# Two Chebyshev graph layers: the norm and weight products ahead of the adjacency blocks, and one block's low part on another engine

### What does this kernel compute?

```python
def _scaled_laplacian(adj):
    A = adj * (1.0 - jnp.eye(n, dtype=adj.dtype))
    deg = A.sum(axis=1)
    safe = jnp.where(deg > 0, deg, 1.0)
    dinv = jnp.where(deg > 0, 1.0 / jnp.sqrt(safe), 0.0)
    return -(dinv[:, None] * A * dinv[None, :])
...
h = relu(layernorm(x));  T1 = L @ h;  T2 = 2 * L @ T1 - h
x = x + h @ Ws[0] + T1 @ Ws[1] + T2 @ Ws[2] + bias
h = relu(layernorm(x));  x_k = adj^k @ h, k = 1, 2, 3, for two equal adjacencies
x = x + sum of x_k @ W1[k]
```

### What was edited?

Layer norm, its transposes and more of the fp32 weight products are issued ahead of the Gram products of the blocks after block 0; the second half of the transposes is evicted by VectorE instead of ScalarE. The filler matmuls after the first 16 are gone. The Gram product of the weights gets its own place after block 1. The degree of block 7 is computed from the fp32 block by fp32 matmuls with ones, so that it needs no scale; its scale and high part are made after the degrees, and its low part on GpSimd in two instructions. Blocks 6 and 7 load their second half first, and block 6 makes its high part in two pieces. The weight preparation of the second layer on GpSimd no longer waits for the first pass's Zl, and two of the four copies of the state products leave PSUM before the split of G.

```diff
-BATCHES = ((0,), (1,), (2,), (3,), (4,), (5,), (6,), (7, 8))
+DIRECT = 7
+POOLED = 7
+WEIGHTS = 8
+ORDER = (0, 1, WEIGHTS, 2, 3, 4, 5, 6, 7)
...
+            def pooled_lo(r):
+
+                pool.wait_ge(adj_landed[r], 16)
+                pool.wait_ge(scaled, place(r) + 1)
...
+                nc.gpsimd.tensor_scalar(A32s[:, :, :], A32[:, r, :, :], scale[:, r:r + 1], 1.0, ALU.mult,
+                                        ALU.mult).then_inc(pool_scaled, 1)
+                pool.wait_ge(pool_scaled, r - POOLED + 1)
                 pool.wait_ge(at_hi, r + 1)
...
+                nc.gpsimd.tensor_tensor(ATl[:, r, :, :], A32s[:, :, :], ATh[:, r, :, :],
+                                        ALU.subtract).then_inc(at_lo_pool, 1)
...
             deviation(0, slice(0, M))
-            adjacency_hi(0)
-            normalise(0, x_in, range(3, 6))
-            adjacency_hi(1)
+            normalise(0, x_in, (3, 5, 6, 7))
             transposed(0, psW[2])
-            adjacency_hi(2)
-            normalise(0, x_in, range(6, 7))
-            adjacency_hi(3)
-            normalise(0, x_in, range(7, M))
-            adjacency_hi(4)
-            transposed(1, psW[3])
+            for r in range(5):
+                adjacency_hi(r)
+            g_to_sbuf(0)
             adjacency_hi(5)
+            g_to_sbuf(1)
             adjacency_hi(6)
+            hw_to_sbuf(0)
+            hw_to_sbuf(1)
+            act.wait_ge(root_in_ready, 2)
+            nc.scalar.activation(root[:, :], root_in[:, :], ACT.Sqrt).then_inc(root_ready, 1)
             adjacency_hi(7)
-            g_to_sbuf(0)
-            g_to_sbuf(1)
-            last_diagonal_hi()
-            act.wait_ge(root_in_ready, 1)
-            nc.scalar.activation(root[:, :], root_in[:, :], ACT.Sqrt).then_inc(root_ready, 1)
             act.wait_ge(z_scale, 1)
             for k in range(M):
                 act.wait_ge(g_copied, k // Q + 1)
                 split_hi(0, k, G[:, k, :], zw0[:, k:k + 1])
-            for i in range(Q):
-                hw_to_sbuf(i)
+            hw_to_sbuf(2)
+            hw_to_sbuf(3)
...
+            def direct_tiles(r, ks, first=False):
+
+                for k in ks:
+                    nc.tensor.matmul(deg_ps[:, r:r + 1], A32[:, r, k, :], ones_32[:, :],
+                                     start=(first and k == ks[0]), stop=False)
...
             keep_clock_up(psW[0], 16)
             adjacency_gram(0)
-            keep_clock_up(psW[0], 2)
-            batch_total(0)
-            keep_clock_up(psW[0], 4)
-            adjacency_gram(1)
-            keep_clock_up(psW[0], 3)
-            batch_total(1)
             pe.wait_ge(xn_first, 1)
             pe.wait_ge(xn_act, 1)
             norm_transposes(0, psW[2])
-            keep_clock_up(psW[0], 1)
-            adjacency_gram(2)
-            keep_clock_up(psW[0], 2)
-            batch_total(2)
-            keep_clock_up(psW[0], 2)
+            block_total(0)
+            pe.wait_ge(xn_second, 1)
+            pe.wait_ge(xn_act, 4)
+            norm_transposes(1, psW[3])
             pe.wait_ge(w0_ready, 2)
             first_products(0)
+            first_products(1)
+            adjacency_gram(1)
+            gram_free(WEIGHTS)
+            gram_of([wcat[0][:, i, :] for i in range(NB[0])], gram_ps(WEIGHTS)).then_inc(gram, 1)
+            first_products(2)
+            block_total(1)
+            block_total(WEIGHTS)
+            first_products(3)
...
             split_degrees(6)
-            second_product(3).then_inc(hw_done, 1)
-            split_degrees(7)
-            second_product(4)
-            second_product(5).then_inc(hw_done, 1)
+            block_total(7)
+            pe.wait_ge(scaled, 8)
+            second_product(6)
             pe.wait_ge(f_col, 1)
             nc.tensor.matmul(f_ps, ones_bf[:, :], squares_bf[:, 1:2, 1], start=True, stop=True).then_inc(f_sum, 1)
-            second_product(6)
+            second_product(7).then_inc(hw_done, 1)
 
             for t in (0, 1):
                 product(0, t, [0])
-            second_product(7).then_inc(hw_done, 1)
             for k in range(1, M):
...
+            dve.wait_ge(consts, 8)
             norm_factors(0, slice(0, M))
             dve.wait_ge(ln_shift, 1)
             normalise(x_in, range(0, 3), xn_first)
...
+            normalise(x_in, range(4, 5), xn_second)
+            block_maximum(0)
+            block_scale(0)
+            transposed_second()
+            block_maximum(1)
+            block_maximum(WEIGHTS)
+            block_scale(1)
+            block_scale(WEIGHTS)
             adjacency_lo_head(0)
...
             nc.vector.tensor_reduce(squares[:, 1:2], rinv[:, :], AX.X, ALU.max).then_inc(f_col, 1)
+            block_scale(7)
             dve.wait_ge(root_ready, 1)
```

More of the change, by code:

```diff
@@ L66, in build @@
         AZl = sb("AZl", [P, M, P], F16)
-        A32z = sb("A32z", [P, P])
+        A32z = sb("A32z", [P, M - DIRECT, P])
+        A32s = sb("A32s", [P, M, P])
         x_in = sb("x_in", [P, M, F])
@@ L133, in build @@
         deg_ps = psY[0][:, 0:M]
-        total_ps = psY[1][:, 0:M + 1]
-        f_ps = psY[1][:, M + 1:M + 2]
+        GRAM_BANKS = (psY[1], psT[1]) * 4 + (psW[0],)
+        f_ps = psY[0][:, M:M + 1]
         b_ps = psT[1][:, 0:P]
@@ L175, in y_tile, with place, gram_ps, total_ps @@
             return Y_BANKS[t][:, 0:F]
[L177 to L183, removed]
+        def place(r):
+            return ORDER.index(r)
+        def gram_ps(r):
+            return GRAM_BANKS[place(r)][:, 0:P]
+        def total_ps(r):
+            return GRAM_BANKS[place(r)][:, P:P + 1]
         def y_count(p, t):
@@ L212, in _ @@
             for r in (M - 2, M - 1):
-                for a in range(2):
+                for a in (1, 0):
                     sp.dma_start(A32[:, r, a * Q:(a + 1) * Q, :].rearrange("p k i -> p (k i)"),
-                                 adj_t[r][:, a * Q:(a + 1) * Q, :].rearrange("p k i -> p (k i)")).then_inc((adj_half[r - M + 2], adj_landed[r])[a], 16)
+                                 adj_t[r][:, a * Q:(a + 1) * Q, :].rearrange("p k i -> p (k i)")).then_inc((adj_landed[r], adj_half[r - M + 2])[a], 16)
             sp.dma_start(wcat[1][:, :, :], w1).then_inc(w1_landed, 16)
@@ L235, in zero_hi, with zero_direct @@
             def zero_hi(r):
-                pool.wait_ge(at_hi, r + 1)
+                if r == M - 2:
+                    pool.wait_ge(at_hi_head, 1)
+                else:
+                    pool.wait_ge(at_hi, r + 1)
                 zero_diagonal(AZh[:, r, :], ATh[:, r, r, :], zd_hi)
             def zero_lo(r):
-                pool.wait_ge(at_lo_head, r + 1)
+                if r < POOLED:
+                    pool.wait_ge(at_lo_head, r + 1)
+                else:
+                    pool.wait_ge(at_lo_pool, r - POOLED + 1)
                 zero_diagonal(AZl[:, r, :], ATl[:, r, r, :], zd_lo)
+            def zero_direct(r):
+                if r >= M - 2:
+                    pool.wait_ge(adj_half[r - M + 2], 16)
+                else:
+                    pool.wait_ge(adj_landed[r], 16)
+                zero_diagonal(A32z[:, r - DIRECT, :], A32[:, r, r, :], zeroed)
+            def pooled_lo(r):
+                pool.wait_ge(adj_landed[r], 16)
+                pool.wait_ge(scaled, place(r) + 1)
+                if r > POOLED:
+                    pool.wait_ge(at_lo_pool, r - POOLED)
+                nc.gpsimd.tensor_scalar(A32s[:, :, :], A32[:, r, :, :], scale[:, r:r + 1], 1.0, ALU.mult,
+                                        ALU.mult).then_inc(pool_scaled, 1)
+                pool.wait_ge(pool_scaled, r - POOLED + 1)
+                pool.wait_ge(at_hi, r + 1)
+                nc.gpsimd.tensor_tensor(ATl[:, r, :, :], A32s[:, :, :], ATh[:, r, :, :],
+                                        ALU.subtract).then_inc(at_lo_pool, 1)
             pool.wait_ge(w0_landed, 16)
@@ L246, in _ @@
             nc.gpsimd.tensor_scalar(wcat[0][:, 0, :], wcat[0][:, 0, :], 2.0, 1.0, ALU.mult, ALU.mult).then_inc(w0_ready, 1)
-            for r in range(M - 1):
+            for r in range(5):
                 zero_hi(r)
-                if r == M - 3:
-                    pool.wait_ge(adj_landed[M - 1], 16)
-                    zero_diagonal(A32z[:, :], A32[:, M - 1, M - 1, :], zeroed)
                 zero_lo(r)
-            pool.wait_ge(z_lo, M)
+            zero_hi(5)
+            zero_direct(7)
+            zero_lo(5)
+            zero_hi(6)
+            zero_lo(6)
             pool.wait_ge(w1_landed, 16)
@@ L258, in _ @@
                 nc.gpsimd.tensor_tensor(wcat[1][:, k, :], wcat[1][:, k, :], wcat[1][:, k + 4, :], ALU.add).then_inc(w1_ready, 1)
+            zero_hi(7)
+            pooled_lo(7)
+            zero_lo(7)
             pool.wait_ge(bias_landed, 16)
@@ L291, in adjacency_hi @@
             def adjacency_hi(r):
+                if r >= M - 2:
+                    act.wait_ge(adj_half[r - M + 2], 16)
                 act.wait_ge(adj_landed[r], 16)
```

(164 more changed lines are left out.)

53 lines of the change are left out of this document (19 added, 34 removed).

### Where does the old version spend its time?

How to read it: one execution, slowest core, us unless ns; L and a number is a source line. 1 busy time by engine, 2 the same in 40 slices (tenths; PEclk the granted TensorE clock), 3 DMA queues, 4 the chain that set the end, 5 groups by cost and what they waited for, 6 DMA issues and landing times.

```text
span 93.4 us, 3108 instructions; the slowest of 8 cores (92.1 to 93.4 us)
## 1 busy us (share of the span) xinstructions
PE 86.1 (92%) x1272; PEld 73.7 (79%) x1272; DVE 57.3 (61%) x228; ACT 40.0 (43%) x84; POOL 21.0 (23%) x52
## 2 busy tenths in 40 slices
PE   0798889899996999999999999999999999999990
PEld 0232456888873999999999849868999999999990
DVE  2006888999977956798989856413496095504211
ACT  4200298997745920164102279489264063300000
POOL 3000314447500399840002008124000000000000
PEclk9999999999999999999999999999999999999999
DMA  0929999981000000000000000000000000000331
GB/s 2 252 114 341 321 323 310 336 300 42 7 0 0 0 7 0 0 11 0 0 11 0 0 0 11 0 0 0 7 0 0 7 0 0 7 0 0 88 90 54
DMA packets 3326, 6.16 MB, mean 66 GB/s; under 512 B 368, under 2 KB 1648, under 8 KB 3312
## 3 DMA queue, kind: packets, MB, share of 16 engines
q1 hardware_dynamic: 3168, 5.70, 20.8%
q10 hardware_dynamic: 144, 0.26, 0.7%
HBM read 5.44 MB, written 0.52 MB: 64 GB/s over the span
## 4 chain that ended last, share of the span: by engine, by line
PE 70%; DVE 16%; DMA 8%; ACT 2%; issue 1%; DVEq 0%; ACTq 0%
DVE ATl L777 9%; PE psW L532 9%; PE psW L535 8%; PE psW L533 8%; DMA x_in<-in_x_dram 8%; PE psT L535 5%; PE psT L533 5%; PE psT L532 5%; PE psY L532 4%; PE psY L535 4%; PE psY L533 4%; DVE bn L706 2%; PE psY L547 2%; PE psW L409 2%; DVE gmax L760 2%; PE psY L553 1%
## 5 line engine op out<-in xcount | busy, mean ns | idle before, releaser
L532 PE MATMUL psW<-Zh,ATh 128*128 128x128 f16 x132 | 24.0, 219 | 0.0
L535 PE MATMUL psW<-Zl,ATh 128*128 128x128 f16 x132 | 24.0, 219 | 0.0
L533 PE MATMUL psW<-Zh,ATl 128*128 128x128 f16 x132 | 24.0, 219 | 0.0
L532 PEld LDWEIGHTS psW<-Zh,ATh 128*128 128x128 f16 x132 | 12.9, 98 | 0.1
L535 PEld LDWEIGHTS psW<-Zl,ATh 128*128 128x128 f16 x132 | 12.9, 98 | 0.1
L533 PEld LDWEIGHTS psW<-Zh,ATl 128*128 128x128 f16 x132 | 12.9, 98 | 0.0
L474 PE MATMUL psW<-idle_src,ident_bf 128*128 128x512 bf16 x30 | 10.1, 476 | 3.0 <-ACT ident_bf L346 3.0
L533 PE MATMUL psT<-Zh,ATl 128*128 128x128 f16 x72 | 12.5, 219 | 0.0
L535 PE MATMUL psT<-Zl,ATh 128*128 128x128 f16 x72 | 12.5, 219 | 0.0
L532 PE MATMUL psT<-Zh,ATh 128*128 128x128 f16 x72 | 12.5, 219 | 0.0
L777 DVE SCALAR_TENSOR_TENSOR ATl<-A,scale,ATh 128x640 f16<-128x640 f32 (+3 forms) x16 | 12.0, 758 | 0.0
(11 more groups left out here) (194 smaller groups left out, 207.6 us busy)
## 6 DMA issues: line engine op xcount, KB each, us to landing
A<-in_adj_dram SPq DMA_DIRECT2D x6, 512.0 KB, 10.5
A<-in_adj_dram SPq DMA_DIRECT2D x4, 256.0 KB, 12.8
out_dram<-result SPq DMA_DIRECT2D x8, 64.0 KB, 1.6
w_in<-in_L_gnn_weight_dram SPq DMA_DIRECT2D x1, 448.0 KB, 15.0
x_in<-in_x_dram ACTq DMA_DIRECT2D x1, 256.0 KB, 7.3
x_in<-in_x_dram SPq DMA_DIRECT2D x1, 256.0 KB, 7.1
w_in<-in_L_gnn_Ws_dram SPq DMA_DIRECT2D x1, 192.0 KB, 8.2
bias_b<-in_L_gnn_bias_dram SPq DMA_DIRECT2D x1, 64.0 KB, 14.7
```

The source lines that it names most:

```text
L532: nc.tensor.matmul(y_tile(p, t), h, z[:, k, :], start=first, stop=False)
L533: nc.tensor.matmul(y_tile(p, t), l, z[:, k, :], start=False, stop=False)
L535: last = nc.tensor.matmul(y_tile(p, t), h, zl[:, k, :], start=False, stop=(k == M - 1 and (p != 2 or t % 2 == 1)))
```

### What were the times without the change?

| | |
|---|---|
| median of 3 runs (range) | 94.73 us (94.57 to 96.85) |
| the profiled execution, its time | 95.12 us |
| its span on the slowest core | 93.4 us |
| spans of the cores | 92.1 to 93.4 us |
| granted TensorE clock | 1.0 of full speed |
| PE busy | 86.1 us (92%) |
| DVE busy | 57.3 us (61%) |
| ACT busy | 40.0 us (43%) |
| POOL busy | 21.0 us (23%) |

### What was predicted before the run?

VectorE was taken to set the pace to the degrees, and TensorE to be full after the first product. The terms 0.5 + 0.3 - 0.5 gave 0.3 us later, taken as 0.2: 94.9 us, range 93.5 to 96.1.

### Did it help?

The edit cost 8.6% of the run time.

The changed kernel takes 103.06 us (median of four, 102.37 to 103.71) against 94.74 us: 1.0863 times the time before, 95% interval 1.0821 to 1.0906. The profiled execution took 102.59 us, with a span of 100.9 us on core 5; before, 95.12 us and 93.4 us on core 4.

A forecast was written before the change was run, and what follows sets the result against it.

The forecast's parts named there:

- GpSimd's low part is wanted only for the eighth product of the first pass, and should be ready.: First pass: block 7's low part, made by GpSimd, needed only by the eighth product; no cost entered in the sum.
- After the first product TensorE is full to the end.: From the first product at 29.52 us TensorE is full, so what moves the first products moves the end.
- The first low part 2.7 us later.: Start: work loaded on VectorE and waits for transposes and fp32 products put the first low part at 16.2 us.
- About 2.2 us taken back until the degrees.: Before root_in: block 7's low part (1.14 us), diagonal, trailing degree matmuls and some waits drop out; root_in some 0.5 us later.
- 0.3 us more from the root to the first Zh.: ScalarE's block 7 high part (1.15 us) and a later-made scale lengthen the old 1.30 us gap by 0.3.
- 0.5 us gained by moving the last state product out of the first products.: The last state product, about 0.5 us of pitch, leaves the Zh-bound first products for TensorE's 0.68 us wait.
- The strongest way to slower: the clock falls after an idle of over 2 us, 97.0 us.: After the first Gram, without fillers, TensorE's clock falls; front-loaded fp32 work adds 2 us or more; slower by over 2%: 0.14.

### Why was the prediction wrong?

I forecast 94.9 us, within 2% of before; it took 103.06. No single cost makes up the 8.3 us. The main cause, and the largest that runs show, is that GpSimd's low part of block 7 stops VectorE in the Zl splits, for which the first pass waits. With that part made by VectorE behind the splits, the kernel took 2.5 us less, both with the changed start (103.06 to 100.6 by the medians, the latter of executions from 98.77 to 101.66) and with the old one (101.02 to 98.49). Undoing the front-loaded start gave 2.0 us (103.06 to 101.02). With both undone 3.7 us were left (98.49 against 94.75). Cut at the same marks on the slowest cores (first low part, root_in, first product, x2), 3.4 us of span are left there: 1.8 between the first product and x2, where the clock reads 0.50 and then 0.58; 1.3 between the first low part and root_in; 0.4 between root_in and the first product, where block 7's high part now stands ahead of the first Zh. These three are read from traces; no run took them out one by one.

- *GpSimd's low part is wanted only for the eighth product of the first pass, and should be ready.* This is the step that failed most. It was ready; I priced its deadline, not what it does to VectorE while it runs. Eight Zl splits took 5.96 us in place of 2.40. The first three took some 2.7 us more beside GpSimd's two passes, one of them 2.29 us beside a subtraction of 2.12; the last five took 0.9 us more beside GpSimd's sums, which the change no longer held behind the last Zl. The same two passes added to the kernel before, with its sums let go in the same way, cost 3.4 us. On the one core of that run whose clock did not fall, the way from root_in to x2 was still 2.8 us longer.
- *After the first product TensorE is full to the end.* This failed with it: from 33 to 37 us TensorE was busy for 2.29 of 4.00 us, with one wait of 1.39 us for a Zl, and at half its clock.
- *The first low part 2.7 us later.* Right in kind: it was 3.4 us later on the slowest core. The old order hid most of a late x, and the new one does not: root_in on the four cores with a late x came 0.6 us behind that on the four with an early one before (26.9 and 26.3 us on average), and 2.4 us behind it after (30.0 and 27.6). With x statistics from 6.97 us the first low part came at 16.31 us in the changed kernel, and at 12.67 with the start as before and block 7's low part on VectorE.
- *About 2.2 us taken back until the degrees.* This failed: on the slowest cores the stretch took 13.65 us against 13.74. Block 7's low part left VectorE, but VectorE then waited 0.98 us for block 6's high part, and block 7's fp32 degree put 1.7 us of matmuls with one column each on TensorE, ahead of block 7's Gram. The maximum over that Gram stayed ahead of root_in in VectorE's order: VectorE waited 0.15 us for it on the slowest core, and 0.55 to 1.86 us on the four cores whose x lands early.
- *0.3 us more from the root to the first Zh.* Near: from root_in to the first product it was 0.42.
- *0.5 us gained by moving the last state product out of the first products.* The move happened, but the stretch behind the first product grew by 3.7 us, as Zl and the clock set it. With block 7's low part on VectorE and ten filler matmuls among the degrees it took 15.92 us against 16.18, but there the fillers had put the first product off by 0.6 us, so no gain is shown.
- *The strongest way to slower: the clock falls after an idle of over 2 us, 97.0 us.* The clock did fall there on three cores (0.53 from 13 to 16.5 us behind 2.73 us of waiting on the slowest). But with the low part on VectorE and the ten fillers among the degrees, seven more fillers in that idle gave nothing (98.59 against 98.56 us). The fall that cost time was a second one, around the degrees, which I had not foreseen; on all cores, also those that were not idle at the start, the clock read 0.50 from 30 to 33 us or close to it.

What makes the clock fall around the degrees stays open. Ahead of it TensorE runs degrees with one column per matmul, the fp32 degree among them, and waits 0.94 us for block 6's maximum, and the wide state products that stood between the degrees before are mostly done. But ten wide fillers there only made the fall later and shorter, and putting state products back among the degrees did not prevent it. The fp32 degree was not taken out alone.

### What carries over to other kernels?

Before work goes to an idle engine, look at what runs beside it, not only at its deadline: two GpSimd passes over a block, with short sums behind them, stretched VectorE's two-input splits from 2.4 to 6.0 us, and TensorE waited 1.39 us for one of them. Work moved ahead of the stage that paces the kernel puts its own inputs on the path: here a late x moved the degrees by 2.4 us on average after the change and by 0.6 before. Compare cores whose inputs land early and late. And where wide matmuls move out of a stretch, read its granted clock as part of the price.

### What did the hardware show that I had not expected?

GpSimd's hold on VectorE is whole, not a share: the same VectorE instruction took 352 ns alone and 2292 ns beside a GpSimd subtraction of 2.12 us, at a granted clock of 0.50 in the changed kernel and of 1.00 in the kernel before with the two passes added. Beside GpSimd's sums of about half a microsecond it took some 540 ns. And TensorE's clock fell in the middle of a kernel that keeps it busy for 88% of its span or more: after waits of about half a microsecond and one microsecond for Zl in the kernel before with GpSimd's passes added (0.61 from 33 to 37 us on the slowest core, while one core of that run kept 1.00), and around degrees that left TensorE formally busy, 3.00 of 3.00 us from 27 to 30 in the changed kernel.
